# Clipped offsets and their products kept in PSUM while they are split, and ScalarE normalises the next rows

## What was changed

The clipped offsets go to two PSUM banks (4 and 5) and the swapped offsets to two others (6 and 7). The remainders of a split, and the sum of the products, overwrite the same banks, so that the SBUF buffers for them are gone. ScalarE takes the positive and negative parts from the clipped offsets, VectorE multiplies them by the swapped ones. The normalisation of the next pair's rows moves from VectorE, where it followed the clip, to ScalarE, at the end of its even step. The swap's matmuls wait for the products of the tile before to have been split.

```diff
         neg, pos = ([halves[u][:, PX0 * k:PX0 * k + PX0] for u in range(2)] for k in range(2))
-        z = take(PX0)
-        rest = [take(PX0) for _ in range(2)]
...
+        whole = [banks(4, 2), banks(6, 2)]
...
 
                 deviation(LAYERS * g + 1)
 
-                def split_terms(s, src, i, k, u, ready):
+                def normalised_rows(n, x, first):
+
+                    if not first:
+                        ac.wait_ge(off_conv, g * N0 + 2 * n)
+                        for u in range(2):
+                            ac.wait_ge(imgs_stored[u], IMG0 * (g * NQ + n))
+                    ac.activation(xq[x][:, :, 2:W + 2], X[:, ds(n * QROWS + PADR - 1, QROWS + 2), :], ACT.Identity,
+                                  bias=nmr[:, 0:1], scale=rstd[:, 0:1]).then_inc(xt1_ready, 1)
+
+                ac.wait_ge(norm_ready, LAYERS * g + 2)
+                ac.wait_ge(pads_ready, 2 * g + 2)
+                for x in range(2):
+                    normalised_rows(x, x, True)
+
+                def split_terms(s, i, k, u, ready):
 
                     def hi():
                         ac.wait_ge(ready, g * N0 + i + 1 + (1 if s else 0))
                         ac.wait_ge(stk_stored[s][u], STK0 * (g * (N0 // 2) + k + 1))
-                        ac.activation(split[s][0][u], src, ACT.Copy).then_inc(hi_ready[s], 1)
+                        if s == 0:
+                            ac.wait_ge(halves_stored[u], HLV0 * (g * (N0 // 2) + k + 1))
+                            ac.activation(pos[u], whole[0], ACT.Relu)
+                            ac.activation(neg[u], whole[0], ACT.Relu, scale=-1.0)
+                        ac.activation(split[s][0][u], whole[s], ACT.Copy).then_inc(hi_ready[s], 1)
 
                     def mid():
                         ac.wait_ge(rest_ready[s], 1 + g * N0 + i + 1)
-                        ac.activation(split[s][1][u], rest[s], ACT.Copy).then_inc(mid_ready[s], 1)
+                        ac.activation(split[s][1][u], whole[s], ACT.Copy).then_inc(mid_ready[s], 1)
                     return hi, mid
 
                 def offsets(i, u):
                     ac.wait_ge(off_conv, 2 + g * N0 + i + 1)
-                    ac.wait_ge(halves_multiplied, g * N0 + i + 1)
                     ac.activation(ofb[u], banks(2 * u, 2), ACT.Identity, bias=v(V_BOFF))\
                       .then_inc(off_biased, 1)
 
-                def swapped_halves(i, k, u):
-                    ac.wait_ge(swapped, g * N0 + i + 1)
-                    ac.wait_ge(halves_stored[u], HLV0 * (g * (N0 // 2) + k + 1))
-                    ac.activation(pos[u], banks(4 + 2 * u, 2), ACT.Relu)
-                    ac.activation(neg[u], banks(4 + 2 * u, 2), ACT.Relu, scale=-1.0).then_inc(halves_ready, 1)
-
-                def offset_step(i, k, u, before):
-
-                    hi, mid = split_terms(0, ofb[u], i, k, u, off_clipped)
+
+                def offset_step(i, k, u, before, ahead=None):
+
+                    hi, mid = split_terms(0, i, k, u, off_clipped)
                     if u == 0:
                         offsets(i, 0)
+                        offsets(i + 1, 1)
+                    hi()
                     if before is not None:
-                        zhi, zmid = split_terms(1, z, i - 1, before, 1 - u, prods_ready)
-                        swapped_halves(i - 1, before, 1 - u)
-                    hi()
-                    if u == 0:
-                        offsets(i + 1, 1)
-                    if before is not None:
+                        zhi, zmid = split_terms(1, i - 1, before, 1 - u, prods_ready)
                         zhi()
                     mid()
                     if before is not None:
                         zmid()
+                    if ahead is not None:
+                        normalised_rows(*ahead, False)
 
                 offset_step(0, 0, 0, None)
-                with ac.Fori(0, N0 // 2 - 1) as j:
-                    offset_step(2 * j + 1, j, 1, j)
-                    offset_step(2 * j + 2, j + 1, 0, j)
-                offset_step(N0 - 1, N0 // 2 - 1, 1, N0 // 2 - 1)
-                zhi, zmid = split_terms(1, z, N0 - 1, N0 // 2 - 1, 1, prods_ready)
-                swapped_halves(N0 - 1, N0 // 2 - 1, 1)
+                offset_step(1, 0, 1, 0)
+                with ac.Fori(0, NQ // 2 - 1) as j:
+                    for x in (1, 0):
+                        n = 2 * j + 2 - x
+                        offset_step(2 * n, n, 0, n - 1, (n + 1, 1 - x))
+                        offset_step(2 * n + 1, n, 1, n)
+                offset_step(N0 - 2, NQ - 1, 0, NQ - 2)
+                offset_step(N0 - 1, NQ - 1, 1, NQ - 1)
+                zhi, zmid = split_terms(1, N0 - 1, N0 // 2 - 1, 1, prods_ready)
                 zhi()
                 zmid()
 
...
 
                 def swap_offsets(i, u):
                     pe.wait_ge(lo_ready[0], 1 + g * N0 + i + 1)
-                    pe.wait_ge(halves_ready, g * N0 + i + 1)
+                    pe.wait_ge(lo_ready[1], 1 + g * N0 + i)
                     for h in range(2):
                         for t in range(3):
-                            last = nc.tensor.matmul(banks(4 + 2 * u + h), swap[:, :],
+                            last = nc.tensor.matmul(banks(6 + h), swap[:, :],
                                                     split[0][t][u][:, BANK * h:BANK * h + BANK],
                                                     start=t == 0, stop=t == 2)
                     last.then_inc(swapped, 1)
...
                 swap_offsets(N0 - 1, 1)
 
 
-                hold(pe, halves_ready, 2 + N0 * (g + 1))
+                hold(pe, lo_ready[1], 1 + N0 * (g + 1))
 
                 def spread_coefs(c, t, k, n):
 
...
                 fill_pads(mv[:, 0:1]).then_inc(pads_ready, 1)
                 ve.wait_ge(pads_ready, 2 * g + 2)
 
-                def normalised_rows(n, x, first):
-
-                    if not first:
-                        ve.wait_ge(off_conv, g * N0 + 2 * n)
-                        for u in range(2):
-                            ve.wait_ge(imgs_stored[u], IMG0 * (g * NQ + n))
-                    normalise(xq[x][:, :, 2:W + 2], X[:, ds(n * QROWS + PADR - 1, QROWS + 2), :]).then_inc(xt1_ready, 1)
-
-                for x in range(2):
-                    normalised_rows(x, x, True)
-
                 def clip_offsets(i, u):
                     ve.wait_ge(off_biased, 2 + g * N0 + i + 1)
-                    nc.vector.tensor_scalar(ofb[u], ofb[u], 1.0, -1.0, ALU.min, ALU.max)\
+                    ve.wait_ge(lo_ready[0], 1 + g * N0 + i)
+                    nc.vector.tensor_scalar(whole[0], ofb[u], 1.0, -1.0, ALU.min, ALU.max)\
                       .then_inc(off_clipped, 1)
 
-                def split_rest(s, src, i, u):
-                    n = g * N0 + i
-                    ve.wait_ge(hi_ready[s], n + 1)
-                    ve.wait_ge(lo_ready[s], 1 + n)
-                    nc.vector.tensor_tensor(rest[s], src, split[s][0][u], ALU.subtract)\
+                def split_rest(s, i, u):
+                    ve.wait_ge(hi_ready[s], g * N0 + i + 1)
+                    nc.vector.tensor_tensor(whole[s], whole[s], split[s][0][u], ALU.subtract)\
                       .then_inc(rest_ready[s], 1)
 
                 def split_lo(s, i, u):
                     ve.wait_ge(mid_ready[s], g * N0 + i + 1)
-                    nc.vector.tensor_tensor(split[s][2][u], rest[s], split[s][1][u],
+                    nc.vector.tensor_tensor(split[s][2][u], whole[s], split[s][1][u],
                                             ALU.subtract).then_inc(lo_ready[s], 1)
 
                 def multiply_halves(i, u):
 
                     n = g * N0 + i
-                    ve.wait_ge(halves_ready, 2 + n + 1)
+                    ve.wait_ge(hi_ready[0], n + 1)
+                    ve.wait_ge(swapped, n + 1)
                     for half, keep in ((pos[u], ALU.max), (neg[u], ALU.min)):
-                        last = stt(out=half, in0=ofb[u], scalar=0.0, in1=half, op0=keep, op1=ALU.mult)
+                        last = stt(out=half, in0=whole[1], scalar=0.0, in1=half, op0=keep, op1=ALU.mult)
                     last\
                         .then_inc(halves_multiplied, 1)
                     ve.wait_ge(halves_multiplied, 2 + n + 1)
-                    nc.vector.tensor_tensor(z, pos[u], neg[u], ALU.add).then_inc(prods_ready, 1)
-
-                def offset_step(i, u, before, ahead):
+                    nc.vector.tensor_tensor(whole[1], pos[u], neg[u], ALU.add).then_inc(prods_ready, 1)
+
+                def offset_step(i, u, before):
 
                     clip_offsets(i, u)
-                    if ahead is not None:
-                        normalised_rows(*ahead, False)
-                    split_rest(0, ofb[u], i, u)
                     if before:
                         multiply_halves(i - 1, 1 - u)
+                    split_rest(0, i, u)
+                    if before:
+                        split_rest(1, i - 1, 1 - u)
```

(18 more changed lines are left out.)

## What the kernel has to compute

```python
off = conv2d(x, w_off, b_off, pad=1, dil=1)
off = jnp.clip(off, -1.0, 1.0)
...
py = off[:, :, 0] + (hh[None, None] + ky[None, :, None, None]).astype(x.dtype)
px = off[:, :, 1] + (ww[None, None] + kx[None, :, None, None]).astype(x.dtype)
y0f = jnp.floor(py)
x0f = jnp.floor(px)
ly = py - y0f
lx = px - x0f
...
samp = gather(y0, x0) * w00 + gather(y0, x0 + 1) * w01 + gather(y0 + 1, x0) * w10 + gather(y0 + 1, x0 + 1) * w11
out = jnp.einsum('bckhw,ock->bohw', samp, w_def.reshape(w_def.shape[0], C, K * K))
...
x = x + _L1_conv_ref(_gn(x), L1_conv_w_off, L1_conv_b_off, L1_conv_w_def, L1_conv_b_def)
```

## Where the time went without the edit

| | before |
|---|---|
| median of three runs | 4604.58 us |
| the profiled execution's own time | 4614.65 us |
| its span | 4612.6 us |
| mean granted TensorE clock | 0.897 |
| PE busy | 3670.6 us (80%) |
| DVE busy | 3400.1 us (74%) |
| ACT busy | 773.7 us (17%) |
| POOL busy | 2245.1 us (49%) |
| in 2610 to 2890 us: PE, DVE, ACT, POOL busy | 113.98, 210.92, 107.57, 120.68 us |

### One profiled run, no edit

The page is one execution under the profiler, slowest core; times in us unless marked ns, Lnnn a source line. Parts: engine busy times, 40 slices in busy tenths (PEclk is TensorE's granted clock), DMA queues, the critical chain, the costliest instruction groups (busy, mean ns, idle before and its releaser), DMA issues.

```text
span 4612.6 us, 77194 instructions
## 1 busy us (share of the span) xinstructions
PE 3670.6 (80%) x23969; PEld 1169.8 (25%) x23997; DVE 3400.1 (74%) x3232; ACT 773.7 (17%) x838; POOL 2245.1 (49%) x1158
## 2 busy tenths in 40 slices
PE   2674449999999986997649543799999999599958
PEld 1331112222222213343213221122222222144422
DVE  3677758888888884677338777688888888577653
ACT  1423320000000012111233233000000000211113
POOL 3135428777787762221002543587777777422100
PEclk9886779999999998998779767899999999799978
DMA  2006679999999973000530266899999999510015
GB/s 98 0 19 205 195 226 317 307 319 310 318 314 312 302 247 99 21 21 0 135 136 0 98 200 195 271 319 315 310 315 304 313 313 321 195 26 26 11 36 162
DMA packets 284533, 879.91 MB, mean 191 GB/s; under 512 B 50777, under 2 KB 83617, under 8 KB 283425
## 3 DMA queue, kind: packets, MB, share of 16 engines
q1 hardware_dynamic: 284448, 878.85, 58.3%
HBM read 696.52 MB, written 153.41 MB: 184 GB/s over the span
## 4 chain that ended last, share of the span: by engine, by line
PE 65%; DVE 11%; issue 10%; ACT 4%; DMA 3%; SPq 3%; POOL 2%; DVEq 1%; ACTq 0%; POOLq 0%
PE ps L1148 25%; PE ps L1122 16%; PE ps L1191 12%; PE ps L1059 3%; PE ps L1232 3%; DVE arena L1441 3%; DVE arena L1392 2%; DMA arena<-padded_images 2%; PE ps L1074 2%; PE ps L1235 1%; DVE X L1573 1%; PE ps L1158 1%; SPq L568 1%; DVE arena L1445 1%; POOL X L725 1%
## 5 line engine op out<-in xcount | busy, mean ns | idle before, releaser
L1499 DVE SCALAR_TENSOR_TENSOR arena<-ps,arena 128x1024 f32<-128x1024 f32 x1536 | 1791.4, 1218 | 288.6 <-PE ps L1122 229.7
L761 POOL TENSOR_TENSOR arena<-arena 128x1024 f32<-128x1024 f32 x768 | 1665.3, 2189 | 585.8 <-PE ps L1148 362.7
L1148 PE MATMUL ps<-arena,wq 128*32 128x512 f32 (+1 forms) x10752 | 1319.0, 601 | 0.0
L1122 PE MATMUL ps<-arena,sel 108*128 108x512 bf16 (+1 forms) x3072 | 840.3, 384 | 63.0 <-DMA arena<-product_splits 39.3
L1122 PEld LDWEIGHTS ps<-arena,sel 108*128 108x128 bf16 (+1 forms) x3072 | 205.5, 97 | 965.0 <-DVE arena L1499 574.6
L1191 PE MATMUL ps<-arena,conv1T 128*128 128x512 f32 x768 | 352.4, 621 | 119.8 <-POOL arena L448 98.6
L1148 PEld LDWEIGHTS ps<-arena,wq 128*32 128x32 f32 (+1 forms) x10752 | 272.4, 109 | 674.5 <-issue 620.3
L926 ACT ACTIVATE arena<-ps 128x512 f32<-128x512 f32 x128 | 76.5, 598 | 2075.5 <-PE ps L1148 2075.5
L1191 PE MATMUL ps<-arena,conv2T 128*128 x768 | 353.2, 620 | 29.1 <-DVE arena L1540 29.1
L1074 PE MATMUL ps<-arena,woffT 32*32 32x512 f32 x4608 | 189.8, 706 | 211.5 <-ACT arena L884 177.6
L1059 PE MATMUL ps<-arena 128*128 128x512 f32 x640 | 295.6, 621 | 39.0 <-POOL X L725 31.3
(11 more groups left out here) (162 smaller groups left out, 2763.4 us busy)
## 6 DMA issues: line engine op xcount, KB each, us to landing
arena<-offset_halves SPq DMA_DIRECT2D x768, 512.0 KB, 6.5
arena<-padded_images SPq DMA_DIRECT2D x1024, 164.8 KB, 4.9
padded_images<-arena SPq DMA_DIRECT2D x128, 528.0 KB, 4.4
arena<-padded_images SPq DMA_DIRECT2D x128, 494.2 KB, 5.9
arena<-arena SPq DMA_DIRECT2D x192, 146.1 KB, 3.2
offset_splits<-arena SPq DMA_DIRECT2D x128, 192.0 KB, 3.7
arena<-corners SPq DMA_DIRECT2D x128, 148.5 KB, 2.8
corners<-arena SPq DMA_DIRECT2D x64, 264.0 KB, 2.6
```

The lines of the kernel that those rows point to most:

```text
L761: po.tensor_tensor(A[x % NA], cf[t % NCF], window(1 + kind, b, tap), ALU.mult)\
L1122: last = nc.tensor.matmul(banks(2 * (n % RING) + h), sel[0:k_rows, tap, b % GP, :], st[kind][e][0:k_rows, PX1 * h:PX1 * h + PX1], start=Tr ...
L1148: last = nc.tensor.matmul(rows(banks(6 + b % 2))[C * q:C * q + C], weights, source, start=of_unit < 2, stop=of_unit >= NITEMS // GB - 2)
L1499: stt(out=A[x % NA], in0=rows(banks(2 * (n % RING), 2)), scalar=0.0, in1=window(1 + kind, b, tap), op0=ALU.max, op1=ALU.mult).then_inc(dve ...
```

## A guess before measuring

The prediction took the offsets stage's serial round of two tiles as the bound: 30.4 us of chained steps plus some 2 us for stores, 32.5 us; 4.9 us less in 14 rounds, 4604.6 - 69 = 4535 us, range 4490 to 4585.

## On the chip

Faster: a run takes 1.6% less time than it did.

The changed kernel takes 4529.26 us, the median of four runs (4527.49 to 4535.56), beside 4606.39 us (4600.84 to 4608.21) for the kernel before: a ratio of 0.9837 with a 95% interval of 0.982 to 0.9854, 77 us less.

A forecast was written before the change was run, and what follows sets the result against it.

The forecast's parts named there:

- The round of two tiles: In the stage that computes offsets, one pass for two tiles: 37.4 us before, 32.5 us forecast, over 14 rounds.
- early taps: First taps of the next convolution, waiting for ScalarE's normalisation in the new round: 7.5 us forecast.
- first swap: Swap of the even offsets, waiting for the early taps and holding up the multiplications: 1.3 us forecast.
- the four subtractions behind it: Four subtractions after the first multiplication and addition, ahead of the second swap: 4.6 us forecast.
- second swap: The round's later swap, behind the four subtractions: 2.3 us forecast.
- multiplication and addition behind it: Multiply and add after the second swap, ahead of the last subtractions and middle copy: 3.6 us forecast.
- The first multiplication and addition: Multiply and add between the first swap and the four subtractions: 5 us forecast.
- contention for SBUF that a PSUM operand would end: Slow VectorE operations in the pair's even half, blamed on GpSimd's differences; one PSUM operand gives 1.22 us a multiplication.
- about 10 us of excess a pair should shrink to the 2 us of the one addition: PSUM operands for clip, subtractions and multiplications end the excess; only the addition still reads two SBUF tiles.
- the normalisation on ScalarE: At the end of ScalarE's even step: about 2.6 us estimated, with early taps, swap and multiplications waiting in turn.
- A hold of ScalarE's halves by SyncE's queue: Stores of halves, queued behind delayed image stores, hold ScalarE's next halves some 2 us, making the round 32.5 us.
- The slower case: PSUM operations stay slow under GpSimd and serial normalise, taps and swap are added: 40 us a pair, 4640 us; slower 0.07.

## Review

### Why the prediction was right, and where its account was not

**The time.** 4535 us was forecast, 4529.26 measured. The round of two tiles, said to take 32.5 us after 37.4 before, took 32.2 to 32.3. Its terms came out as well: early taps 6.85 and 7.70 us (7.5 said), first swap 1.24 (1.3), the four subtractions behind it 4.8 (4.6), second swap 2.34 (2.3), multiplication and addition behind it 3.6 (3.6). The first multiplication and addition, said to take 5 us, took 3.9 in one pair and 5.2 in the next.

**The contention.** The prediction read VectorE's slow operations beside GpSimd's differences (two multiplications 6.06 us against 2.35 elsewhere, a subtraction 3.38 against 1.22) as contention for SBUF that a PSUM operand would end. That was shown: with the differences cut to one row the old kernel's two multiplications fell to 2.77 us together, the subtraction to 1.23 us and the time by 84 us, and with PSUM operands they take 1.2 us each beside full differences. The excess of about 10 us a pair was larger than the 5.9 us of these two rows; in the even half the addition (3.60 us) and a second subtraction (2.94) paid it too. The Trainium skill, SBUF — State Buffer, section "Who interferes with whom", says that a VectorE instruction with at most one SBUF input, outside its two-port modes, does not contend with GpSimd; by that rule the multiplication is safe with its swapped operand in PSUM, and the trace agrees with 1.22 us on average.

**Where the gain comes from: the step that does not hold as put.** The step "about 10 us of excess a pair should shrink to the 2 us of the one addition" was right for subtractions and multiplications. (The addition took 1.54 us in one pair and 2.81 in the next, and the clip, counted among those that gain, went from 0.69 to 1.22 us.) As the whole source of the gain it does not hold. The main cause of the measured outcome is the new order of the work together with one PSUM operand, the multiplication's: these two alone brought the kernel from 4606 to 4513.7 us, and the normalisation on ScalarE gives 23 us back.

In the new order ScalarE takes the positive and negative parts from the clipped offsets before the swap, so that nothing stands between the swap and the multiplication, and the splits of two tiles go back to back, so that ScalarE's copy of one runs beside VectorE's subtraction for the other. With that order alone (the normalisation on VectorE, no PSUM operand beside the differences, and a stand-in tile in SBUF for the swapped offsets) the kernel took 4553.2 us, 53 less than before, and VectorE's waits fell from 32.7 to 13.7 us in four pairs while its busy time did not fall. Reading the swapped offsets from PSUM brought it to 4513.7 us, 40 less. Moving clipped offsets, remainders and sums to PSUM as well gave 4506.7 us, 7 less and hardly clear of the spread, though it removed 27.5 us of busy time in four pairs.

These shares hold for this sequence of steps only. With contention ended first, by cutting the differences in the old order, the kernel took 4522.7 us, 84 less, and from there the changed kernel, cut in the same way, is only 27 us faster (4495.4). Both ways stop at the same round of 30.7 to 30.8 us, where SyncE's queue of stores has hardly a gap left, so that what the second step adds is cut off. The old order with PSUM operands was not run, so it is open how much of the gain the operands would bring by themselves.

The prediction named neither the order nor the waits for ScalarE's copies in the kernel before (25 us of VectorE's time from 2640 to 2760 us). It reached the right sum because it added up the new round as a chain, into which the order went unnamed.

**The normalisation on ScalarE.** It was said to put 2.6 us and the early taps and the swap onto the path. It took 2.31 us, and VectorE waited 8.4 to 9.8 us a pair for the swap behind the taps. With the normalisation back on VectorE the kernel took 4506.7 us, so this part of the change costs 23 us. Moved alone into the old kernel it costs 35 us (4641.8), although it ends most of the contention there by itself: VectorE's waits rise to 83 us in four pairs.

**The stores.** A hold of ScalarE's halves by SyncE's queue, some 2 us a pair, was forecast; it shows as a wait of VectorE for ScalarE of 0.8 to 2.8 us a pair. The queue plays a larger part than that. Behind normalisation and differences come four groups of stores and a fifth, and 5.1 us until the images have landed and the buffer is free for the next rows. This chain ended 0.7 us before ScalarE was through with its copies, so it did not set the round by itself. The fourth group, the halves, did take part: ScalarE waited 5.72 us for it, VectorE then 2.76 us for ScalarE in the same pair, and the copies behind that ran up to the next normalisation. As VectorE's wait was only 0.8 to 2.8 us, its own chain is nearly as long: the two set the round together. That the queue is the next limit is read from the traces (three kernels made in different ways stop at rounds of 30.7 to 30.8 us with the queue full, and ScalarE waited 107 us for it in 14 tiles of the kernel with the normalisation on VectorE); stores were not taken away to prove it. In the changed kernel the late normalisation opens a gap of 2.1 to 2.6 us in the queue ahead of one image store a pair; with the differences cut the gap is gone and the time is 34 us less.

**The slower case.** PSUM operations that stay slow beside GpSimd, with the serial path added (40 us a pair, 4640 us), did not come: those operations were at 1.22 us. The old order with the late normalisation gave just that time, by waits and not by contention.

### What to carry to other kernels

Write the limiting engine's round as busy time plus waits before crediting a gain to either. Here a reordering took out 53 us through waits while the busy time did not fall, and 27.5 us of busy time in four pairs, taken out afterwards, came back as waits. Look also for the floor that several improvements share, here a full store queue: they do not add up, and the one made first takes the credit. Moving an operation to an idle engine helps only if it still runs as early: at the end of ScalarE's step it held up taps, swap, differences and stores, for 1.5 us of VectorE's time. Where two engines contend in SBUF, look for the one operand that already lies in PSUM and read it there without a copy.

### What the runs showed of the hardware

Contention hits both engines. Beside VectorE's operations on two SBUF operands, GpSimd's difference of 1188 elements took 3.66 us against 2.71. A GpSimd operation of 132 elements took 1.46 us beside such an operation of 1.23 us, and 0.40 us alone (the changed kernel with short differences): it takes about the length of the other's instruction. The Trainium skill, SBUF — State Buffer, section "Who interferes with whom", says that a VectorE instruction with two SBUF inputs contends with a GpSimd instruction that reads SBUF, and calls the shared port pair an exclusive lock; the trace agrees with these numbers.

A PSUM output does not help where both inputs lie in SBUF: the addition took 2.81 us beside the differences in the changed kernel, 1.23 us without them. Nor is the clip from SBUF to SBUF safe with its one input: behind a difference that was still running it took 2.65 us in the kernel with the new order and only the multiplication reading PSUM, against 0.69 us with GpSimd idle.

The clip took 0.69 us from SBUF to SBUF and 1.22 us from SBUF to PSUM. The Trainium skill, VectorE: DVE Perf Modes, section "Why PSUM operands drop a tier", says that a PSUM operand takes fp32 down to single rate; 1.22 against 0.69 us agrees.

The swap's matmuls took 1.24 us right behind the taps, at a granted clock of 1.00 (2.4 GHz), and 2.34 us at 0.50 (1.2 GHz), after 4.75 us of idle TensorE in the changed kernel and 7.2 us in the one before.
